# Two-layer graph attention: source columns by one transpose, weight constants early, flag read before the last store lands

## What was changed

- The six `row_ps` multiplications of each tile are gone. After the last tile TensorE transposes the source half of `sd` once, ScalarE and VectorE split the 32 x 128 result, and a spread is eight multiplications of 128 columns with a broadcast column of an identity, instead of two of 512.
- W, its transpose and a are loaded after the near half of the adjacency, ahead of the far half. VectorE squares W, and TensorE makes the norms and W a right behind the first turned tile. VectorE takes them after the first mask.
- The bias product uses 128 rows (zeros but two) instead of 33.
- One adjacency check of the first batch moves into layer 1; one GpSimd subtraction for the second batch moves ahead of the last tile's scaling; some of VectorE's splits for the next batch are reordered.
- In the closing, head 2 is divided and finished on VectorE while the last head is multiplied, and the last head has the same two additions.
- The wait for the last stores stands behind the reading of the flag, on the sync engine alone (on the others only where the general program runs).

```diff
         gate = sb("gate", [P, KT])
-        bias_rows = sb("bias_rows", [33, D], F16)
-        twos = sb("twos", [33, P], F16)
+        bias_rows = sb("bias_rows", [P, D], F16)
+        twos = sb("twos", [P, P], F16)
         eps = sb("eps", [P, RT])
...
         edge_rhs = sb("edge_rhs", [P, 2, RT, H, F1], F16)
-        src_rows = sb("src_rows", [64, N], F16)
+        src_rows = sb("src_rows", [2 * RT * H, P], F16)
         boosted = sb("boosted", [P, RT, F1])
...
-        PAIRS = RT // 2
-        ROW_BANKS = (2, 3, 2, 3)
-
-        def row_cut(pair):
-            return slice(pair * 2 * P, (pair + 1) * 2 * P)
-
-        def row_ps(pair):
-            return ps[0:H, ROW_BANKS[pair], 0:2 * P]
-
-        CLOSING_STEP = RT // 4
-        CLOSING_STORES = range(0, RT, CLOSING_STEP)
+        NODE_ROWS = RT * H
+        FREE = (RT - 1) * P // 2
+        wa_sums = ps[:, 7, FREE:FREE + KT * 2 * H]
+        norm_sums = ps[:, 7, FREE + KT * 2 * H:FREE + KT * 2 * H + 2]
+        sd_turned = ps[0:NODE_ROWS, 2, 0:P]
+
+        CLOSING_STEP = RT // CLOSING_STORES
         SRC_BANK = 4
...
                             sp.dma_start(adj_cols[:, rows, half * HN:(half + 1) * HN], adjT_halves[b, half, :, rows]).then_inc(arrived, 16)
+                        if half == 0:
+                            load_constants()
                     sp.dma_start(x_rows[:], x_tiles[b]).then_inc(x_rows_in, 16)
-                    load_constants()
                     return
...
             store_closing()
-            sp.wait_ge(stored, (B - 1) * 32 + len(CLOSING_STORES) * 16)
...
             nc.gpsimd.memset(ident_half[:], 0.0)
-            nc.gpsimd.memset(head_pick[:], 0.0)
             pool.drain()
...
             for part in range(2):
+                own = slice(NODE_ROWS * part, NODE_ROWS * (part + 1))
                 pool.drain()
-                block_of = head_pick[32 * part:32 * part + 32]
-                nc.gpsimd.affine_select(out=block_of, in_=block_of, compare_op=ALU.not_equal, fill=1.0,
-                                        base=0, pattern=[[-1, H], [0, P]], channel_multiplier=1)
+                nc.gpsimd.tensor_copy(pick[own], ident_half[own, own])
             pool.drain()
-            nc.gpsimd.memset(a_wide[:], 0.0)
-            nc.gpsimd.memset(src_rows[:], 0.0).then_inc(pool_consts, 1)
+            nc.gpsimd.memset(a_wide[:], 0.0).then_inc(pool_consts, 1)
             pool.wait_ge(consts_made, 1)
...
                     split_alpha(b, 0)
+                    if b == 0:
+                        widen_a()
...
                 finish_last(4)
-                if b == 0:
-                    widen_a()
                 for t in range(RT):
...
                         finish_last(5)
+                    if t == 7:
+                        prepare_next(1)
                     scale_rows(b, t)
...
                         finish_last(1)
-                        prepare_next(1)
                 if closing(b):
-                    for h in range(H - 1):
+                    for h in range(H - 2):
                         divide(b, h)
-                        if h >= 1:
-                            add_relu(h - 1)
-                if closing(b):
-                    add_relu(H - 2)
+                        add_relu(h)
                 prepare_next(3)
...
                         act.wait_ge(constants_in, 48)
-                        nc.scalar.activation(W_hi[:, :, 0:D], W_ext[:, :, 0:D], ACT.Copy, scale=SCALE).then_inc(w_split, 1)
-                        nc.scalar.activation(W_sq[:, :, 0:D], W_ext[:, :, 0:D], ACT.Square).then_inc(w_squared, 1)
+                        nc.scalar.activation(W_hi[:, :, 0:D], W_ext[:, :, 0:D], ACT.Copy, scale=SCALE).then_inc(w_high, 1)
                 prepare_next(0)
...
-                def rows_part(pair):
-                    act.wait_ge(rows_ready, b * PAIRS + pair + 1)
-                    nc.scalar.activation(src_rows[0:H, row_cut(pair)], row_ps(pair), ACT.Copy, scale=1 / SCALE).then_inc(rows_high, 1)
+                def high_rows():
+                    act.wait_ge(src_turned, b + 1)
+                    nc.scalar.activation(src_rows[0:NODE_ROWS], sd_turned, ACT.Copy).then_inc(rows_high, 1)
...
                             finish_last(part)
+                    if t == 2:
+                        check_adj(RT - 2)
                     if t < RT:
                         x1_part(t)
-                    if t == RT + 1:
-                        rows_part(PAIRS - 1)
                     if t >= 2:
                         take_values(t - 2)
-                    if t in (4, 6):
-                        check_adj(RT - 4 + t // 2)
-                    if t % 2 and 3 <= t < RT + 1:
-                        rows_part((t - 3) // 2)
+                    if closing(b) and t == 4:
+                        check_adj(RT - 1)
+                high_rows()
                 def grow_closing(h):
-                    if h == H - 1:
-                        act.wait_ge(last_divided, 1)
+                    if h >= H - 2:
+                        act.wait_ge(last_divided, h - H + 3)
                     else:
                         act.wait_ge(closing_divided, h + 1)
                     nc.scalar.activation(closing_exp[:, :, h, :], attended[:, :, h, 0:F], ACT.Exp).then_inc(closing_grown, 1)
-                    if h < H - 1:
+                    if h < H - 2:
                         act.drain()
...
-            def square_norms():
+            def weigh_constants():
                 pe.wait_ge(w_squared, 1)
-                pe.wait_ge(masked, RT - 1)
-                for c in range(KT):
-                    last = nc.tensor.matmul(ps[:, 4, 0:D], ones[:], W_sq[:, c, 0:D], start=(c == 0), stop=(c == KT - 1))
+                for half in range(2):
+                    for c in range(KT):
+                        last = nc.tensor.matmul(norm_sums[:, half:half + 1], W_sq[:, c, half * P:(half + 1) * P], ones[:, 0:1],
+                                                start=(c == 0), stop=(c == KT - 1), skip_group_check=True)
                 last.then_inc(norms_ready, 1)
...
                     for k in range(KT):
-                        last = nc.tensor.matmul(ps[:, 5, c * 2 * H:(c + 1) * 2 * H], WT[:, k, c * P:(c + 1) * P],
-                                                a_wide[:, k].rearrange("p s h -> p (s h)"), start=(c == 0 and k == 0),
-                                                stop=(c == KT - 1 and k == KT - 1), skip_group_check=True)
+                        last = nc.tensor.matmul(wa_sums[:, c * 2 * H:(c + 1) * 2 * H], WT[:, k, c * P:(c + 1) * P],
+                                                a_wide[:, k].rearrange("p s h -> p (s h)"), start=(k == 0),
+                                                stop=(k == KT - 1), skip_group_check=True)
                 last.then_inc(wa_ready, 1)
...
                     if b == 0 and t == 0:
-                        pe.wait_ge(norms_taken, 2)
-                        pe.wait_ge(w_split, 4)
+                        pe.wait_ge(w_split, 3)
                     if t >= 2:
                         pe.wait_ge(values_taken, b * RT + t - 1)
-                    if t in (RT // 2, RT // 2 + 2):
-                        pe.wait_ge(rows_split, b * PAIRS + t // 2 - 1)
                     terms = [(lhs, rhs, c) for lhs, rhs in ((x1_hi, W_hi), (x1_hi, W_lo), (x1_lo, W_hi)) for c in range(KT)]
-                    for n, (cols, w, c) in enumerate(terms):
-                        last = nc.tensor.matmul(row_ps(t // 2)[:, t % 2 * P:(t % 2 + 1) * P], w[:, c, D:D + H], cols[:, t, c, :],
-                                                start=(n == 0), stop=(n == len(terms) - 1))
-                    if t % 2 == 1:
-                        last.then_inc(rows_ready, 1)
                     for n, (cols, w, c) in enumerate(terms):
...
                         turn(s - 1)
+                        if b == 0 and s == 1:
+                            weigh_constants()
                     if s == 2 and later(b) or s >= 3:
                         add_up(s - 2)
-                    if b == 0 and s == RT:
-                        square_norms()
                     if s >= RT:
...
                         pe.wait_ge(src_copied, b * H + h)
-                    for half in range(2):
-                        last = nc.tensor.matmul(ps[:, SRC_BANK + half, :], head_pick[:, h, :], src_rows[:, half * HN:(half + 1) * HN],
+                    for t in range(RT):
+                        last = nc.tensor.matmul(banks(SRC_BANK, 2)[:, t * P:(t + 1) * P],
+                                                pick[:, t * H + h:t * H + h + 1].to_broadcast([2 * NODE_ROWS, P]), src_rows[:],
                                                 start=True, stop=True)
...
                 fill(0, 4)
+                pe.wait_ge(sd_ready, (b + 1) * RT)
+                nc.tensor.transpose(sd_turned, sd[:, 0].rearrange("p t h -> p (t h)"), ident[:]).then_inc(src_turned, 1)
                 pe.wait_ge(peaks_ready, b + 1)
```

(122 more changed lines are left out.)

## The computation

```python
# layer 0: a gated score of every pair, leaky, masked by adj, sigmoid
e0 = leaky(einsum('bid,bjd->bij', x * a0[:, 0], x))
alpha = sigmoid(where(adj == 1, e0, neg_inf))      # likewise adj == 2, 3, 4 with a1, a2, a3
x = layernorm(x + einsum('bij,bjd->bid', alpha, x) + bias)
# layer 1: attention with 4 heads
Wh = (x @ W).reshape(B, N, H, F)
e_src = einsum('bnhf,hf->bnh', Wh, a_src)
e_dst = einsum('bjhf,hf->bjh', Wh, a_dst)
e = where(adj > 0, leaky_relu(e_src[:, :, None, :] + e_dst[:, None, :, :], 0.2), -1e9)
alpha = softmax(e, axis=2)
x = layernorm(x + elu(einsum('bijh,bjhf->bihf', alpha, Wh)))
```

## Where the time went without the edit

| | us |
|---|---|
| median of 3 runs | 251.82 (251.7 to 252.17) |
| the profiled execution's own time | 251.89 |
| its span on the slowest core | 250.1 (cores: 249.3 to 250.1) |
| TensorE busy (PE) | 214.1, 86% of the span |
| VectorE busy (DVE) | 200.1, 80% |
| ScalarE busy (ACT) | 186.1, 74% |
| GpSimd busy (POOL) | 66.6, 27% |

### Its profile

One profiled execution on the slowest core, in us unless ns is written; L12 is line 12 of the kernel. 1 busy time (PEld: TensorE's weight loads), 2 busy tenths in 40 slices (PEclk: granted clock), 3 DMA queues, 4 the chain that ended last, 5 costly groups with the idle time before them and its releaser, 6 DMA issues.

```text
span 250.1 us, 7413 instructions; the slowest of 8 cores (249.3 to 250.1 us)
## 1 busy us (share of the span) xinstructions
PE 214.1 (86%) x3052; PEld 178.3 (71%) x3052; DVE 200.1 (80%) x461; ACT 186.1 (74%) x287; POOL 66.6 (27%) x94
## 2 busy tenths in 40 slices
PE   8696999999998989997979879999999999798000
PEld 8354678886636989997867658777679999798000
DVE  2896689866679999999969599986699999986950
ACT  2779999773867998976699976858689999682130
POOL 6323354464000000000053785632000020506030
PEclk9998899999999999999999999999999999999755
DMA  5999204002994000000000000020200000000031
GB/s 119 285 307 312 75 4 143 30 0 85 275 301 184 3 3 3 3 3 3 5 3 0 0 3 0 3 85 0 86 3 4 3 3 3 3 4 3 0 130 45
DMA packets 7521, 15.75 MB, mean 63 GB/s; under 512 B 795, under 2 KB 3132, under 8 KB 7228
## 3 DMA queue, kind: packets, MB, share of 16 engines
q1 hardware_dynamic: 7340, 15.24, 19.8%
q10 hardware_dynamic: 144, 0.00, 0.0%
HBM read 13.15 MB, written 2.10 MB: 61 GB/s over the span
## 4 chain that ended last, share of the span: by engine, by line
PE 38%; DVE 22%; issue 12%; ACT 8%; DVEq 7%; POOL 4%; DMA 2%; ACTq 2%; POOLq 1%; SPq 0%
PE ps L1133 13%; PE ps L1018 8%; PE ps L1137 5%; PE ps L1052 4%; DVE weights L1433 4%; PE ps L978 3%; DMA x_cols<-in_xT_halves 2%; PE ps L1047 2%; DVEq L1318 2%; DVE weights L1428 1%; DVE gated_lo L1259 1%; ACT edge L672 1%; ACT alpha L823 1%; DVE edge_rhs L1460 1%; PE ps L1032 1%
## 5 line engine op out<-in xcount | busy, mean ns | idle before, releaser
L1133 PE MATMUL ps<-step_rhs,weights 128*128 128x130 f16 x1024 | 82.8, 219 | 4.8 <-DVE weights L1433 4.6
L1133 PEld LDWEIGHTS ps<-step_rhs,weights 128*128 128x128 f16 x1024 | 63.5, 97 | 6.9 <-DVE weights L1433 3.4
L1137 PE MATMUL ps<-edge_rhs,edge 128*128 128x65 f16 x768 | 67.2, 193 | 0.0
L823 ACT ACTIVATE alpha<-weights,dst_steep 128x1024 bf16<-128x1024 f32 x58 | 62.6, 1138 | 6.2 <-DVE weights L1433 5.4
L1137 PEld LDWEIGHTS ps<-edge_rhs,edge 128*128 128x128 f16 x768 | 58.9, 97 | 0.0
L1018 PE MATMUL ps<-x_parts,weights 128*128 128x256 f16 x384 | 45.3, 275 | 2.3 <-DVE x_rows L1316 2.3
L1018 PEld LDWEIGHTS ps<-x_parts,weights 128*128 128x128 f16 x384 | 37.3, 99 | 7.2 <-issue 2.6
L515 POOL TENSOR_TENSOR values<-alpha,values 128x896 f16<-128x896 f32 (+7 forms) x15 | 19.2, 1279 | 86.1 <-ACT alpha L660 72.0
L1433 DVE TENSOR_TENSOR weights<-alpha,edge 128x1024 f16<-128x1024 bf16 x58 | 39.4, 700 | 0.6 <-ACT alpha L823 0.6
L580 POOL TENSOR_TENSOR prod_full<-prod_full,inv_sum 128x512 f32<-128x512 f32 x4 | 5.3, 1335 | 49.9 <-DVE inv_sum L1557 49.9
L723 ACT ACTIVATE step_rhs<-adj_cols,minus_one 128x1024 f16<-128x1024 int32 x16 | 18.2, 1141 | 0.4
(11 more groups left out here) (194 smaller groups left out, 404.6 us busy)
## 6 DMA issues: line engine op xcount, KB each, us to landing
adj_cols<-in_adjT SPq DMA_DIRECT2D x9, 512.0 KB, 11.9
adj_cols<-in_adjT_halves SPq DMA_DIRECT2D x6, 512.0 KB, 13.2
x_cols<-in_xT_halves SPq DMA_DIRECT2D x4, 512.0 KB, 6.1
x_rows<-in_x_tiles SPq DMA_DIRECT2D x2, 1024.0 KB, 12.5
out<-prod_leak SPq DMA_DIRECT2D x2, 512.0 KB, 3.0
out<-x_rows SPq DMA_DIRECT2D x4, 256.0 KB, 2.5
adj_cols<-in_adjT_halves SPq DMA_DIRECT2D x2, 256.0 KB, 11.4
W_ext<-in_W SPq DMA_DIRECT2D x1, 256.0 KB, 14.4
```

The source lines that it names most:

```text
L823: nc.scalar.activation(above[:, k % RING, :], src_all[:, h, :], ACT.Relu, bias=dst_steep[:, t, h:h + 1], scale=STEEP).then_inc(above_ready, 1)
L1133: last = nc.tensor.matmul(bank[:, at:at + 2 * F1], step[:, n % STEPS, own], step_rhs[:, part, j, h, :], start=(h >= 1 and i % 3 == 0 and j ...
L1137: last = nc.tensor.matmul(bank[:, at + F1:at + 2 * F1], edge[:, j, own], edge_rhs[:, part, j, h, :], start=False, stop=(j == RT - 1 and pa ...
```

## Measured

The kernel now needs 3.5% less time.

The changed kernel takes 243.06 us (median of 4 runs, 242.92 to 243.95) against 252.0 (251.7 to 252.44): a ratio of 0.965, 95% interval 0.962 to 0.968, or 8.9 us less. The prediction was 244.2 us, with a range of 241.3 to 247.8. Times of runs here are medians of those in which no die was held at a lower clock.

What follows compares the result with a forecast made beforehand. The prediction took TensorE to set the pace where the change acts most. Its terms, -6.0 - 1.7 + 0.3 + 2.4 - 2.0 - 0.6 = -7.6, led from 251.8 to 244.2 us, range 241.3 to 247.8.

Steps and rivals of the forecast that it cites:

- The main cause: Projection: sixteen tiles each lose 0.43 us of source-row multiplications on TensorE, 6.9 us by the rows; credited 6.0 us.
- The seam after the projection: After the projection, a longer chain costs 0.6 us and dearer spreads the rest: 1.2 us per batch, 2.4 in all.
- The constants: First batch's sums: work on W and a, moved between t=0 and t=1, frees 1.7 us, may cost 0.3 early.
- The end: End of the kernel: flag read while the last store flies saves 2.0 us; one VectorE addition less saves 0.6.

## Looking back

### Why the prediction was right, and where its steps missed

**The main cause: TensorE does 0.43 us less per tile in the projection.** The forecast said that six source-row multiplications per tile, sixteen tiles in all, lie on the path that sets the end, and credited 6.0 us. The projections got 3.9 and 2.1 us shorter, and with those multiplications put back on TensorE alone, without readers, the kernel took 248.9 us instead of 243.1: 5.9 of the 8.9 us, of which 5.2 stand in the two projections. So the 6.0 us that the projections gained equal the credit by luck: the deleted work was worth 5.2, and 0.8 came from something that the forecast didn't have. The two batches share it unevenly. Before the change the first batch's projection was 0.8 us slower than the second's, since one normalisation of VectorE took 2.21 us beside a GpSimd subtraction (timeline before):

```profile
60.24 2.13 POOL L474 TENSOR_TENSOR cols_lo<-x_cols,cols_hi 128x1024 f16<-128x1024 f32 x1
60.31 2.21 DVE L1328 TENSOR_SCALAR x_rows<-x_rows,moments,rstd 128x256 f32<-128x256 f32 x1 [0.44 <-POOL rstd L523]
```

The same operation takes 0.38 us elsewhere, and the change moves that subtraction ahead. The Trainium skill says, in "SBUF — State Buffer", section "SBUF: two separate sides", that VectorE and GpSimd share one pair of ports under an exclusive lock, and that, where VectorE's instruction is in a two-port mode or reads two operands from SBUF, whichever comes second blocks for the whole instruction of the first. The trace agrees with such a block: the two end within 0.15 us of each other. That this move is what gave the 0.8 us was not run alone; ScalarE's row copies left the stage at the same time.

In the second batch the shorter tile meets the next limit. ScalarE's adjacency check stands ahead of a tile's copy, and TensorE waits (timeline of the changed kernel):

```profile
165.68 1.15 ACT L721 ACTIVATE step_rhs<-adj_cols,minus_one 128x1024 f16<-128x1024 int32 x1
...
167.00 0.38 ACT L763 ACTIVATE x_parts<-ps 128x256 f16<-128x256 f32 x1
...
167.42 0.42 DVE L1339 TENSOR_TENSOR x_parts<-ps,x_parts 128x256 f16<-128x256 f32 x1 [0.48 <-ACT x_parts L763]
...
167.99 0.41 PE L1033 MATMUL ps<-ident,x_rows 128*128 128x128 f32 x2 [0.61 <-DVE x_parts L1339]
```

With that check moved into the later steps this stage went from 8.8 to 8.2 us, and the way from the last step to the flag from 11.0 to 11.6, in one run: the check cost as much in either place.

**The seam after the projection: mis-sized.** The forecast added 1.2 us per batch, 0.6 for a transpose, a copy and a subtraction after the last tile, and the rest because eight small multiplications were taken to cost 0.9 us instead of 0.60. The stretch from the projection to the first step, in the first and the second batch, changed by -0.1 and +0.3 us. The eight take 0.62 us, since their weight loads and multiplications overlap at some 0.08 us each, and the subtraction fell from 0.41 to 0.28 us, which pays for part of the new chain.

**The constants: the sign was wrong.** The forecast freed 1.7 us late and charged 0.3 early for moving the work on W and a, a gain of 1.4. With loads and work both put back late the kernel took 242.3 us, 0.8 less than the changed kernel; the ranges overlap, but the last sum of the first batch also starts 0.8 us earlier. The 1.7 was right at its place: from the end of the sum ahead of that work to the end of the sum behind it TensorE took 3.17 us, and 4.91 with the work put back there. But TensorE waits 0.5 to 0.6 us for VectorE two sums earlier, which it didn't with the work late, and the early place cost 1.9 in that pair of profiles: it was not an idle gap. VectorE waits 1.64 us for the load with its square, ahead of the first mask, and TensorE 0.93 for GpSimd's copies. With only the loads early ScalarE waited up to 1.44 us, in three of eight cores, for the far half of the adjacency that they had pushed back.

**The end: right in sum, by other terms.** Reading the flag while the stores fly was to give 2.0 us; the wait put back cost 1.5 in the stretch from the flag to the end, and 2.0 in a time of two runs. One addition less in VectorE's closing was to give 0.6 at the end; from VectorE's first work on the last head's result to the flag it gave 0.3 (10.2 to 9.9 us), but that work starts 1.0 us after the last step instead of 0.5, since the work for head 2 now ends after TensorE's last multiplication, and the stretch from the last step to the flag got 0.2 longer. The gain lies ahead of it: VectorE no longer waits 2.3 us for GpSimd's addition among the last head's steps, and the steps got 1.1 us shorter. With the closing put back those two stretches together grew by 0.9 us. So the 2.6 us of the forecast stand against about 2.4 here (1.5 and 0.9), too much for the flag and too little for the closing.

**A term that the forecast left out: the bias product.** With 33 of 128 rows TensorE's loads stood idle ahead of each product; with 128 rows, two of them used, they don't. Groups of instructions over the span, busy us, mean ns, then idle us before them, before the change and after:

```profile
L1022 PEld LDWEIGHTS ps<-bias_rows,twos 33*128 33x128 f16 x16 | 1.5, 93 | 3.4 <-issue 3.4
```

```profile
L1023 PEld LDWEIGHTS ps<-bias_rows,twos 128*128 128x128 f16 x16 | 1.6, 98 | 0.2
```

The Trainium skill, "TensorEngine Tiling (Array Packing)", section "Key Properties", says that a change of tiling mode drains TensorE; if 33 rows among 128 count as such a change, which no run shows, the trace agrees with 0.21 us at each of the sixteen. Where TensorE waits for nothing, that time comes back whole (timeline, two bias products with one sum between them, before the change and after):

```profile
49.60 0.28 PE L1022 MATMUL ps<-bias_rows,twos 33*128 33x256 f16 x1
52.54 0.28 PE L1022 MATMUL ps<-bias_rows,twos 33*128 33x256 f16 x1
```

```profile
51.32 0.27 PE L1023 MATMUL ps<-bias_rows,twos 128*128 128x256 f16 x1
54.05 0.27 PE L1023 MATMUL ps<-bias_rows,twos 128*128 128x256 f16 x1
```

That is 2.94 and 2.73 us, in all eight cores and in both batches. It also shows in the stretch from the last sum to the values, -0.2 and -0.3 us, and in 28.1 us instead of 28.8 for the second batch's sums in cores at the full clock. The change of the bias product was not run alone.

So the errors nearly cancelled: the seam was 2 us too dear, the constants 2 us too cheap, and the bias product, left out, added a gain. The sum of the forecast, -7.6, came within 1.3 us of the measured -8.9, on the strength of its largest term, and by luck in the rest.

### What to carry to other kernels

When one engine's chain in a stage has no gap, work deleted from it is worth its full time until the next engine's largest piece shows: look for that piece (here a 1.15 us check on ScalarE) before crediting all tiles alike. An idle gap early in a kernel isn't free room for work whose operands are still being loaded: check when they land, and what the loads push back. A small product that runs in the same shape as its neighbours can be cheaper than a smaller one that doesn't (here by 0.21 us a product).

### What was not expected of the hardware

Eight multiplications of 128 columns, with a weight made of one broadcast column, take 0.62 us together, about as long as two of 512 columns (0.60).

In the changed kernel's profile TensorE's granted clock falls to its lower level (1.2 of 2.4 GHz) for 3.4 us near 141 us in four of the eight cores, in the second batch's sums; before the change it did so in none there. Stretches of core 0, with the drop, and of core 7, without; busy time of PE, PEld, DVE, ACT and POOL, then the granted clock, the share of DMA and GB/s:

```profile
135.50:139.50 4.00, 2.53 (x24) 1.70 (x21) 2.62 (x4) 3.86 (x8) 2.74 (x3) 1.00 0.00 0
139.50:144.50 5.00, 4.51 (x27) 3.49 (x28) 4.67 (x16) 3.01 (x6) 4.81 (x6) 0.67 0.01 3
```

```profile
136.50:140.50 4.00, 2.60 (x24) 1.76 (x22) 2.56 (x3) 3.86 (x8) 2.81 (x3) 1.00 0.00 0
140.50:145.50 5.00, 4.44 (x44) 4.05 (x45) 4.67 (x16) 3.94 (x10) 4.74 (x6) 1.00 0.00 0
```

TensorE was busy 2.53 and 2.60 us of these first 4 us, and 2.04 of the 4 us right before the fall at 141.2 (core 0) and at the same work 1 us later (core 7), so this alone doesn't tell the two apart. In the profiles of the six experiments one to five cores show the same drop. The sums of the second batch take 29.3 us in the cores with the drop and 28.1 in the others. The time is that of the slowest core, which is one of the four: of the 9.8 us that the median core gained (249.65 to 239.85) 0.9 is missing from the slowest (250.1 to 241.2). Why the drop comes in some cores stays open.
